# Job rows transposed by the transfers that load them, in place of TensorE transposes

## The chip, the core and the metric

The kernel runs on one core of one Trainium2 chip. The metric is the device time of one execution in microseconds (us).

## What is computed

One decoder block of a gated cross-attention model: masked attention of x (8 sequences of 256 tokens, 512 features) over a context, then a mixture of experts. The part that the change touches is the routed half of the mixture: each token goes to 2 of 8 experts, scaled by its score, and each expert is a gated two-layer network.

```python
routed = xt[token_idx]
routed = (routed.astype(jnp.float32) * scores_sorted[:, None]).astype(x.dtype)
xb = routed.astype(jnp.bfloat16)
for e in range(NUM_EXPERTS):
    h = jax.nn.silu(xb @ w1e.T) * (xb @ w3e.T)
    oe = (h @ w2e.T).astype(routed.dtype)
    out_r = out_r + jnp.where((expert_ids == e)[:, None], oe, 0.0)
hs = jax.nn.silu(xt @ shared_w1.T) * (xt @ shared_w3.T)
out = hs @ shared_w2.T
out = out.at[token_idx].add(out_r)
```

## The kernel before

Attention runs sequence by sequence. The engines' programs are written out by hand, in "units" u of a sequence b, and each engine runs its own list in that order, waiting on counting semaphores. While a sequence is attended, the projections of the next and the routing of an earlier one are put between its units as "items" (Q, K, V, W, X, G, R and so on). W is the output projection of attention: on TensorE it waits for `a_lo`, which GpSimd makes of values that SyncE's transfers bring (`load_values` and `load_r`, with `store_r` ahead of them).

Routed tokens are scattered by GpSimd (`send`) to rows of a DRAM table `xg_d`, region by region for each expert. A row holds 512 bfloat16 values and one float32, the score: 257 words, `ROW`. The table is filled in two phases (sequences 0 to 5, then 6 and 7), and each phase is worked off in "jobs" of 128 rows of one expert: 31 jobs and 15 jobs, `NJ` = 46. Which rows and which expert a job has is known only at run time: `job(k)` on SyncE and `expert(k)` on TensorE load it into a register (`value_load`).

The jobs go through a pipeline of steps. Steps 0 to 40 stand in the programs from unit 17 of the second last pass on, between the last attention items of sequence 7; the rest follows. In a step s:

- SyncE loads the rows of a job up to 7 steps ahead into one of `NX` = 8 buffers (`tile_in`, L579), each loaded again once `s_xT` and `s_hid` show it read. The first four loads stand in unit 12, ahead of the residual load (L546); four more stand at step 0, ahead of L528 (`load_values`) and L535 (`store_r`).
- TensorE turns job s+1 (`turn_in`, 4 transposes of 128x128, L1495), multiplies job s by w1 and w3 (`products`, 4 matmuls, L1513), loads the expert of s+1, turns the hidden values of job s-1 (`turn`, L1520) and multiplies job s-2 by w2 (`down_again`, L1530).
- VectorE copies job s+1 out of PSUM (`turned_in`, L1195), copies the turned hidden values (`turned`, L1200) and makes the hidden values of job s (`gated`, L1189). Between steps 3 and 4 it waits in `second_scores` (L1137) for a scatter of GpSimd.
- ScalarE applies silu to job s (L941), copies the result of job s-2 (L946) and issues its store to `og_d` (L951); three result buffers.

When all 31 jobs of the first phase have landed in `og_d`, GpSimd gathers the two expert results of each token, 24 gathers for 12 token tiles (`fetch`, L736). TensorE adds the pairs in steps 37 to 48 (`sums`), VectorE combines them with the rest, SyncE stores. When all 46 have landed, 8 more gathers follow, and the end.

Of the kernel before, what the change touches and what calls it, by code (L numbers as in the profile page):

```python
# [114 lines left out]
def build(nc, x, ctxT, bc_mask, bc_maskT, pad_mask, g_xattn, g_ffn, WqT, bq, WkT, bk, WvT, bv, WoT, bo,  # L115
          gateT, expert_bias, w13T, w2T, s1T, s2T, s3T, ident_in, out):
    with ExitStack() as ctx:
# [137 lines left out]

        flat = room[:, :, :].rearrange("p a n -> p (a n)")
        NX, NEAR = 8, 4
        xr_near = flat[:, 0:NEAR * ROW].rearrange("p (k n) -> p k n", k=NEAR)
        xT = flat[:, 1152:1152 + D].bitcast(BF16).rearrange("p (k c q) -> p k c q", k=2, c=DC)
        hid = flat[:, 1664:1664 + HID].bitcast(BF16).rearrange("p (k n) -> p k n", k=2)  # L260
        NO = 3
        pf = probs[:, :, :].rearrange("p a n -> p (a n)")
# [1 line left out]
        hidT = pf[:, 512:512 + HID].bitcast(BF16).rearrange("p (k c q) -> p k c q", k=2, c=HC)  # L264
        o_row = pf[:, 1024:1024 + NO * D // 2].bitcast(BF16).rearrange("p (k n) -> p k n", k=NO)
        twin = pf[:, 2048:2048 + NT * ROW].rearrange("p (t n) -> p t n", t=NT)
        xr_far = pf[:, 2564:2564 + (NX - NEAR) * ROW].rearrange("p (k n) -> p k n", k=NX - NEAR)
        k_first = pf[:, 0:2 * L].bitcast(F32R).rearrange("p (h q) -> p h q", h=2)

        def rows_of(k):  # L270
            k = k % NX
            return xr_near[:, k] if k < NEAR else xr_far[:, k - NEAR]

        def k_staged(b):
            return k_first if isinstance(b, int) and b == 0 else k_sg
# [2 lines left out]
        ps2 = [ctx.enter_context(nc.psum_tensor(f"ps2_{i}", [P, 2, L], F32)) for i in range(2)]  # L278
        psa = [ctx.enter_context(nc.psum_tensor(f"psa_{i}", [P, 512], F32)) for i in range(2)]
        psm = [ctx.enter_context(nc.psum_tensor(f"psm_{i}", [P, 512], F32)) for i in range(2)]  # L280
        ps_x = psa[0][:, 0:D // 2].bitcast(BF16).rearrange("p (c q) -> p c q", c=DC)
        ps_t = psa[1][:, 0:HID // 2].bitcast(BF16).rearrange("p (c q) -> p c q", c=HC)
        ps_h, ps_o = ps1, [ps[:, :, :].rearrange("p a q -> p (a q)") for ps in ps2]

# [67 lines left out]
        s_yw = sem("s_yw")  # L352
        s_yb = sem("s_yb")
        s_tin = [sem(f"s_tin{i}") for i in range(NX)]
        s_xT = sem("s_xT")
        s_xTc = sem("s_xTc")
        s_up = sem("s_up")
        s_sl = sem("s_sl")
        s_hid = sem("s_hid")
# [91 lines left out]
        def _(sp):  # L451
# [112 lines left out]
            def tile_in(k):  # L564
                if k == 0:
                    sp.wait_ge(s_spare, 32)
                    sp.wait_ge(s_vtmp, B)
                    sp.wait_ge(s_kw, 32 * B)
                    for i in range(2):
                        sp.wait_ge(s_qw[i], 64 * B)  # L570
                if k in (0, JOBS[0]):
                    p = phase(k)
                    sp.wait_ge(s_table, (TABLE + 1) * p + LISTED)
                    sp.wait_ge(s_pads, 16 * E * (p + 1))
                    for i in range(2):
                        sp.wait_ge(s_sent[i], 16 * NT * (SPLIT, B)[p])
                wait(sp, s_xT, k - NX + 1)
                wait(sp, s_hid, k - NX + 1)
                sp.dma_start(rows_of(k), xg_d.rearrange("(t p) n -> t p n", p=P)[job(k)]).then_inc(s_tin[k % NX], 16)  # L579

            def load_y(first, n):

# [294 lines left out]
        def _(act):  # L877
# [60 lines left out]
            def silu(k):  # L938
                act.wait_ge(s_up, k + 1)
                wait(act, s_hid, k - 1)  # L940
                act.activation(up[:, k % 2], ps_h[k % 2][:, 0, :], ACT.Silu, scale=rows_of(k)[:, ROW - 1:ROW]).then_inc(s_sl, 1)  # L941

            def result(k):
                act.wait_ge(s_dn, k + 1)
# [66 lines left out]
        def _(dve):  # L1011
# [174 lines left out]
            def gated(k):  # L1186
                dve.wait_ge(s_sl, k + 1)
                wait(dve, s_hT, k - 1)
                dve.scalar_tensor_tensor(hid[:, k % 2], ps_h[k % 2][:, 1, :], rows_of(k)[:, ROW - 1:ROW], up[:, k % 2],  # L1189
                                         ALU.mult, ALU.mult).then_inc(s_hid, 1)  # L1190

            def turned_in(k):
                dve.wait_ge(s_xT, k + 1)
                wait(dve, s_up, k - 1)
                dve.tensor_copy(xT[:, k % 2], ps_x).then_inc(s_xTc, 1)  # L1195

            def turned(k):
                dve.wait_ge(s_hT, k + 1)
# [11 lines left out]
                    .then_inc(s_sum, 1)  # L1210

            def step_of(s):
                if s == 0:
                    turned_in(0)
                if s + 1 < NJ:
                    turned_in(s + 1)
                if 0 <= s - 1 < NJ:
                    turned(s - 1)
                if s < NJ:
                    gated(s)  # L1220
                if 0 <= s - FIRST_SUM - 1 < SPLIT * NT:
                    combine(s - FIRST_SUM - 1)
# [136 lines left out]
        def _(pe):  # L1359
# [19 lines left out]
            def item(name, b, n, par, idx, bank=None):  # L1379
# [13 lines left out]
                elif name[0] == "V":  # L1393
                    for t in range(NT):
                        last = plain_mm(m[:, t * P:t * P + P], [c_raw[:, c, t * P:t * P + P] for c in range(DC)],
                                        [Wv[:, c * P:c * P + P] for c in range(DC)])
                elif name == "R":
                    if isinstance(b, int) and b == 0:
                        pe.wait_ge(s_iota, 5)
                    pe.wait_ge(s_rt, b * ROUTE + 15)  # L1400
                    for t in range(NT):
                        at = t * E
                        for j in range(t):
                            pe.matmul(m[:, at:at + E], ones[:, :], both[:, j, :], start=(j == 0), stop=False)
                        pe.matmul(m[:, at:at + E], earlier[:, :], both[:, t, :], start=(t == 0), stop=True)
                    at = NT * E
                    for j in range(NT):
                        last = pe.matmul(m[:, at:at + E], ones[:, :], both[:, j, :], start=(j == 0), stop=(j == NT - 1))
                elif name[0] == "Q":
                    pe.wait_ge(s_free, idx["T1"] + 1)  # L1410
                    last = split_mm(m[:, 0:L], cols(Wq, D, k * P, k * P + P), toks(x_hi, x_lo, 0, L))
                elif name[:2] == "MT":
                    pe.wait_ge(s_mx, b * UNITS + 8 * k + 8)
                    last = pe.transpose(m[0:65, 0:P], mx[:, k % 2, :], ident[:, :])
                elif name[0] == "W":
                    pe.wait_ge(s_alo, b * 2 + 2)
                    if isinstance(b, int) and b == 0:
                        pe.wait_ge(s_wlo, N_W[1])
                    last = split_mm(m[:, :], toks(a_hi, a_lo, k * P, k * P + P), cols(Wo, D, 0, D))
                elif name[0] == "G":  # L1420
                    pe.wait_ge(s_free, idx["X1"] + 1)
                    for t in range(NT):
                        at = 2 * t * E
                        for c in range(DC):
                            pe.matmul(m[:, at:at + 2 * E], x_hi[:, c, t * P:t * P + P],
                                      gate[:, c].rearrange("p h e -> p (h e)"), start=(c == 0), stop=False)
                            last = pe.matmul(m[:, at:at + E], x_lo[:, c, t * P:t * P + P], gate[:, c, hi], start=False,
                                             stop=(c == DC - 1))
                elif name[0] == "H":
                    if bank is None:  # L1430
                        pe.wait_ge(s_free, idx["X1"] + 1)
                    else:
                        pe.wait_ge((s_xTc, s_hTc)[k], NJ)
                    for i, w in enumerate((S1, S3)):
                        last = split_mm(m[:, i * L:i * L + L], cols(w, HID, k * P, k * P + P), toks(x_hi, x_lo, 0, L))
                elif name[0] == "D":
                    pe.wait_ge(s_glo, b * HC + HC)
                    last = split_mm(m[:, :], toks(g_hi, g_lo, k * P, k * P + P, HC), cols(S2, D, 0, D, HC))
# [45 lines left out]
                                         probs[:, slot, (j % 2) * L:(j % 2) * L + L], start=(kc == 0), stop=(kc == 1))  # L1484
                last.then_inc(s_pv, 1)

            def turn_in(k):
                pe.wait_ge(s_tin[k % NX], 16 * (k // NX) + 16)
                if k == 0:
                    pe.wait_ge(s_aev, B * G)  # L1490
                    pe.wait_ge(s_cprep, 5)
                wait(pe, s_xTc, k)
                got_x = rows_of(k)[:, 0:D // 2].bitcast(BF16)
                for c in range(DC):
                    last = pe.transpose(ps_x[:, c, :], got_x[:, c * P:c * P + P], ident_b[:, :])  # L1495
                last.then_inc(s_xT, 1)

            def expert(k):
                p = phase(k)
                if k in (0, JOBS[0]):  # L1500
# [4 lines left out]
            def products(k, e):  # L1505
                if k == 0:
                    pe.wait_ge(s_mx, B * UNITS)
                    pe.wait_ge(s_w13, 16 * E)
                pe.wait_ge(s_xTc, k + 1)
                wait(pe, s_hid, k - 1)  # L1510
                o = ps_h[k % 2][:, :, :].rearrange("p a n -> p (a n)")
                for c in range(DC):
                    last = pe.matmul(o, xT[:, k % 2, c, :], w13[:, e, c, :], start=(c == 0), stop=(c == DC - 1))  # L1513
                last.then_inc(s_up, 1)

            def turn(k):
# [36 lines left out]
            def program(masked):  # L1553
                experts = {}

                def step(s):
                    if s == 0:
                        turn_in(0)
                    if s + 1 < NJ:
                        turn_in(s + 1)  # L1560
                    if s == 0:
                        experts[0] = expert(0)
                    if s < NJ:
# [104 lines left out]
```

## Time and profile before

| | before |
|---|---|
| median of 3 runs | 683.67 us (670.56 to 689.35) |
| the profiled execution | 673.5 us, of which the span is 672.0 us |
| TensorE matmul busy | 588.5 us (88%) |
| VectorE busy | 430.0 us (64%) |
| ScalarE busy | 283.3 us (42%) |
| GpSimd busy | 186.4 us (28%) |
| mean granted TensorE clock | 0.899 |
| pipeline of jobs, first row transpose to last result | 529.2 to 651.5 us |

Busy shares are means over the whole span; the change touches only its last 146 us. In rows, PE is TensorE, PEld its weight load, DVE VectorE, ACT ScalarE, POOL GpSimd and SP SyncE; a q behind the name is the engine's sequencer, which issues DMAs.

### The profile page before, as it was taken

Reading aid. Unit: us, or ns where it says so; the run is one execution under the profiler, and the core shown is the slowest. Engines: PE = TensorE matmul, PEld = TensorE weight load, DVE = VectorE, ACT = ScalarE, POOL = GpSimd, SP = SyncE. Lnnn points to the kernel's source line nnn. Section 1 sums busy time; section 2 is a strip of 40 time slices with the busy share of each in tenths; the row PEclk is TensorE's granted clock in tenths of the full one; section 3 lists DMA queues with packets and bytes.
Section 4 is the critical chain, followed back from the end, with each engine's and each line's share of the span. In section 5 each row is a group of like instructions: output and inputs, shape, how many; then the busy total and the mean of one; then the engine's idle time right before and its main releaser. Section 6 shows DMA issues by size and latency. Waiting matters only on the chain.

```text
span 672.0 us, 14087 instructions
## 1 busy us (share of the span) xinstructions
PE 588.5 (88%) x3940; PEld 422.8 (63%) x3953; DVE 430.0 (64%) x1000; ACT 283.3 (42%) x569; POOL 186.4 (28%) x234
## 2 busy tenths in 40 slices
PE   2659899999989999999999999999899688889974
PEld 2637567777758776877776687776567345434452
DVE  4256676669755866586687768676953436755644
ACT  2103555454443543354444435444425434635430
POOL 7400003111330151024113401521460330220754
PEclk9868959999987998799988989998669689989989
DMA  5495555665654556166545645555751552695874
GB/s 190 97 236 169 146 134 182 185 143 157 203 135 108 184 177 150 42 211 177 138 119 170 168 123 183 187 107 142 157 138 40 166 174 72 198 274 162 276 239 156
DMA packets 76386, 107.75 MB, mean 160 GB/s; under 512 B 11320, under 2 KB 52920, under 8 KB 75704
## 3 DMA queue, kind: packets, MB, share of 16 engines
q1 hardware_dynamic: 62440, 84.15, 43.0%
q0 software_dynamic: 6144, 16.81, 11.1%
q10 hardware_dynamic: 7760, 6.27, 3.0%
q8 instruction: 22, 0.36, 0.2%
q14 instruction: 20, 0.16, 0.1%
HBM read 68.04 MB, written 44.92 MB: 168 GB/s over the span
## 4 chain that ended last, share of the span: by engine, by line
PE 44%; issue 18%; DMA 15%; DVE 8%; POOL 8%; ACT 3%; SPq 2%; ACTq 1%; POOLq 0%; DVEq 0%
PE psm L1365 18%; PE psa L1483 5%; PE ps L1451 5%; PE ps L1470 4%; POOL back L736 3%; PE psm L1376 3%; DMA og_d<-probs 3%; DMA q_d<-room 2%; PE ps L1513 2%; POOL a_dn L775 2%; DMA a_lo<-r_d 2%; PE ps L1530 2%; DMA back<-og_d,Wkv 2%; DVE mx L1311 2%; DMA x_n<-in_x 1%
## 5 line engine op out<-in xcount | busy, mean ns | idle before, releaser
L935 ACT ACTIVATE probs<-ps 128x512 f32<-128x512 f32 x256 | 148.2, 596 | 136.2 <-PE ps L1470 134.7
L1311 DVE TENSOR_REDUCE mx<-ps 128x2 f32<-128x512 f32 x256 | 173.0, 685 | 39.2 <-PE ps L1451 37.7
L1451 PE MATMUL ps<-kst,qst 65*128 65x256 f32 x512 | 126.9, 335 | 15.5 <-DVE mx L1311 12.9
L1451 PEld LDWEIGHTS ps<-kst,qst 65*128 65x128 f32 x512 | 97.0, 213 | 63.7 <-DVE mx L1311 32.4
L1470 PE MATMUL ps<-qst,kst 66*128 66x512 f32 x256 | 115.9, 455 | 7.4 <-ACT probs L935 7.1
L1483 PE MATMUL psa<-probs,v_st 128*32 128x256 f32 x1024 | 79.1, 433 | 0.0
L1470 PEld LDWEIGHTS ps<-qst,kst 66*128 66x128 f32 x256 | 52.5, 206 | 14.8 <-ACT probs L935 13.1
L775 POOL TENSOR_TENSOR a_dn<-a_dn,a_lo 128x512 f32<-128x512 f32 x16 | 20.4, 1275 | 131.1 <-DMA a_lo<-r_d 131.1
L1365 PE MATMUL psm<-x_hi,Wq 128*128 128x256 f32 x256 | 52.6, 290 | 2.6 <-DVE x_lo L1234 2.6
L1513 PE MATMUL ps<-w,room 128*128 x174 | 49.9, 408 | 1.2 <-DVE room L1195 0.7
L1483 PEld LDWEIGHTS psa<-probs,v_st 128*32 128x32 f32 x1024 | 29.0, 118 | 32.7 <-issue 20.5
L767 POOL COPY v_st<-v_tmp 128x64 f32<-128x64 f32 x32 | 8.1, 256 | 145.4 <-PE psa L1483 110.2
L1365 PEld LDWEIGHTS psm<-x_hi,Wq 128*128 128x128 f32 x256 | 42.6, 195 | 3.9 <-DVE x_lo L1234 3.9
L736 POOL DMA_INDIRECT back<-og_d,Wkv x32 | 30.5, 954 | 37.5 <-DMA og_d<-probs 28.7
L913 ACT ACTIVATE room<-psm,bq_c 128x256 fp32r<-128x256 f32 x32 | 15.2, 473 | 57.1 <-PE psm L1365 43.3
L724 POOL DMA_INDIRECT xg_d<-x_row,here x30 | 30.5, 1016 | 29.8 <-DVE here L1125 23.1
L1389 PE MATMUL psm<-ident,x_n 128*128 128x128 f32 x128 | 21.1, 292 | 18.2 <-DVE x_n L1070 9.5
L946 ACT ACTIVATE probs<-ps 128x512 bf16<-128x512 f32 x46 | 27.4, 596 | 22.9 <-PE ps L1530 16.0
L1365 PE MATMUL psm<-x_lo,Wq 128*128 128x256 f32 x128 | 36.7, 287 | 0.0
L1242 DVE SCALAR_TENSOR_TENSOR room<-psm,bq_c,room 128x256 fp32r<-128x256 f32 x32 | 15.4, 482 | 29.4 <-ACT room L913 28.8
L1365 PE MATMUL psm<-x_hi,S_hi 128*128 128x256 f32 x112 | 32.5, 290 | 0.3 <-DVE x_lo L1266 0.3
L1365 PE MATMUL psm<-x_hi,S_lo 128*128 128x256 f32 x112 | 32.4, 289 | 0.0
(196 smaller groups left out, 1107.3 us busy)
## 6 DMA issues: line engine op xcount, KB each, us to landing
qst<-q_d SPq DMA_DIRECT2D x32, 384.0 KB
q_d<-room SPq DMA_DIRECT2D x32, 256.0 KB, 2.4
a_d<-a_sb SPq DMA_DIRECT2D x32, 256.0 KB, 3.0
og_d<-probs ACTq DMA_DIRECT2D x46, 128.0 KB, 2.5
x_n<-in_x SPq DMA_DIRECT2D x8, 512.0 KB, 3.9
room<-in_ctxT SPq DMA_DIRECT2D x8, 512.0 KB, 6.4
q_d<-room SPq DMA_DIRECT2D x32, 128.0 KB, 3.8
a_dn<-a_d SPq DMA_DIRECT2D x16, 256.0 KB
```

The lines of the kernel that those rows point to most:

```text
L724: pool.indirect_dma_start(out=xg_d, out_offset=bass.IndirectOffsetOnAxis(ap=here[:, t, half:half + 1], axis=0), in_=rows[:, t, :], in_offs ...
L736: pool.indirect_dma_start(out=back[:, i % NG, k], out_offset=None, in_=og_d[i // (SPLIT * NT)], in_offset=bass.IndirectOffsetOnAxis(ap=the ...
L775: pool.tensor_tensor(half, half, a_lo[:, 2 * h:2 * h + 2, :].bitcast(F32), ALU.mult).then_inc(s_an, 1)
L935: act.activation(probs[:, v % 8, :], ps2[v % 2][:, :, :].rearrange("p h q -> p (h q)"), ACT.Exp, scale=HD ** -0.5).then_inc(s_exp, 1)
L946: act.activation(o_row[:, k % NO], ps_o[k % 2], ACT.Copy).then_inc(s_res, 1)
L1311: dve.tensor_reduce(mx[:, c % 2, 0:8 * NT].rearrange("p (h t) -> p h t", t=NT)[:, h:h + 2, w // 2], ps1[u % 2][:, :, :], AX_X, ALU.max)\
L1365: last = pe.matmul(outp, a[i][c], w[j][c], start=(c == 0 and i == j), stop=(c == n - 1 and i == lo))
L1389: last = pe.transpose(m[:, c * P:c * P + P], x_n[:, k, c * P:c * P + P], ident[:, :])
L1451: last = pe.matmul(o[:, i, :], qst[0:ROW_MAX, c, h, t * P:t * P + P], kst[0:ROW_MAX, c, g % 2, :], start=(i == 0 or not masked), stop=not ...
L1470: pe.matmul(o[:, :, :], kst[0:STACK, c, g % 2, kc * P:kc * P + P], qst[0:STACK, c, h:h + 2, :], start=not masked, stop=True).then_inc(s_p2, 1)
L1483: last = pe.matmul(o[32 * j:32 * j + 32, 0:L], v_st[:, kc, g, :], probs[:, slot, (j % 2) * L:(j % 2) * L + L], start=(kc == 0), stop=(kc = ...
L1513: last = pe.matmul(o, xT[:, k % 2, c, :], w13[:, e, c, :], start=(c == 0), stop=(c == DC - 1))
```

## The change

`tile_in` issues two transfers for a job. The first reads the 128 rows of 512 bfloat16 values and writes them transposed, as 4 blocks of 128x128, straight to the layout that `products` takes as its stationary operand. The second brings the scores: the last two words of each row, 8 bytes, to a small array `marks`. Both raise `s_tin` of the buffer by 16, so `products` waits for 32 a round. `turn_in` on TensorE and `turned_in` on VectorE are gone, and with them the semaphores `s_xT` and `s_xTc`, the PSUM view `ps_x` and the double buffer `xT`. A buffer is now free once `products` has read it (`s_up`), not once it was turned.

```diff
-        xr_near = flat[:, 0:NEAR * ROW].rearrange("p (k n) -> p k n", k=NEAR)
-        xT = flat[:, 1152:1152 + D].bitcast(BF16).rearrange("p (k c q) -> p k c q", k=2, c=DC)
+        xT_near = flat[:, 0:NEAR * D // 2].bitcast(BF16).rearrange("p (k c q) -> p k c q", k=NEAR, c=DC)
+        marks = flat[:, 1152:1152 + 2 * NX].rearrange("p (k n) -> p k n", k=NX)
...
-                wait(sp, s_xT, k - NX + 1)
+                wait(sp, s_up, k - NX + 1)
                 wait(sp, s_hid, k - NX + 1)
-                sp.dma_start(rows_of(k), xg_d.rearrange("(t p) n -> t p n", p=P)[job(k)]).then_inc(s_tin[k % NX], 16)
+                tile = xg_d.rearrange("(t p) n -> t p n", p=P)[job(k)]
+                sp.dma_start_transpose(out=xT_of(k), in_=tile[:, 0:D // 2].bitcast(BF16)).then_inc(s_tin[k % NX], 16)
+                sp.dma_start(marks[:, k % NX], tile[:, ROW - 2:ROW]).then_inc(s_tin[k % NX], 16)
...
-            def turned_in(k):
-                dve.wait_ge(s_xT, k + 1)
-                wait(dve, s_up, k - 1)
-                dve.tensor_copy(xT[:, k % 2], ps_x).then_inc(s_xTc, 1)
...
-            def turn_in(k):
-                pe.wait_ge(s_tin[k % NX], 16 * (k // NX) + 16)
...
-                for c in range(DC):
-                    last = pe.transpose(ps_x[:, c, :], got_x[:, c * P:c * P + P], ident_b[:, :])
-                last.then_inc(s_xT, 1)
...
-                pe.wait_ge(s_xTc, k + 1)
+                pe.wait_ge(s_tin[k % NX], 32 * (k // NX) + 32)
                 wait(pe, s_hid, k - 1)
                 o = ps_h[k % 2][:, :, :].rearrange("p a n -> p (a n)")
                 for c in range(DC):
-                    last = pe.matmul(o, xT[:, k % 2, c, :], w13[:, e, c, :], start=(c == 0), stop=(c == DC - 1))
+                    last = pe.matmul(o, xT_of(k)[:, c, :], w13[:, e, c, :], start=(c == 0), stop=(c == DC - 1))
```

`silu` and `gated` take their scale from `marks` in place of the last word of the row.

First place, SyncE's queue at the fourth row load (a job's tile number, a 257-word row per partition to `room`) and the residual load behind it. Before:

```order
L562 TENSOR_LOAD Wkv
L562 ISA x2
L579 ISA
L579 DMA room<-xg_d 128x257
L546 DMA x<-in_x 128x2x512
L521 DMA den<-a_sb 16x1x64 x2
L513 DMA a_d<-a_sb 128x2x256
```

The same place in the changed program:

```order
L562 TENSOR_LOAD Wkv
L562 ISA x2
L580 ISA
L580 DMA_TRANSPOSE room<-xg_d 128x4x128
L581 ISA
L581 DMA room<-xg_d 128x2
L546 DMA x<-in_x 128x2x512
L521 DMA den<-a_sb 16x1x64 x2
L513 DMA a_d<-a_sb 128x2x256
```

Each of the four row loads ahead of the residual load has become two issues and one more register instruction; the same holds for the four ahead of L528 and L535, and for the other 38.

Second place, TensorE's queue where a step ends and the next begins: the last matmul by w2 (L1530, in the changed program L1514), the row transposes (L1495) and the first products (L1513, now L1497). Before:

```order
L1530 ISA
L1530 MATMUL ps_0<-w,probs 128x512
L1495 MATMUL psa<-ident_b,probs 128x128 x4
L1513 ISA
L1513 MATMUL ps_1<-w,room 128x512
```

The same place in the changed program:

```order
L1514 ISA
L1514 MATMUL ps_0<-w,probs 128x512
L1497 ISA
L1497 MATMUL ps_1<-w,room 128x512
L1497 ISA
```

The four transposes are gone from every step, and nothing else stands in another order.

## Rows read from the trace of the kernel before

**Rows 1.** Chain that ended last, 520 to 672 us: start, us, what.

```profile
534.03 2.34 POOL x L786
...
537.94 5.58 DMA xg_d<-x_row,here
...
543.62 0.43 DVE room L1195
...
617.21 1.71 DMA og_d<-probs
...
619.71 1.01 POOL back L736
...
653.97 0.94 POOL back L736
```

**Rows 2.** Waits, 619 to 672 us: total, times, longest.

```profile
POOL back L736 <- DMA og_d<-probs: 28.7, 3, 23.9
POOL back L736 <- issue: 8.8, 29, 0.3
```

**Rows 3.** Timeline, PE: start, us, line, operation, [idle before <-releaser].

```profile
606.85 0.39 PE L1495 MATMUL psa<-ident_b,probs 128*128 128x128 bf16 x4
607.07 1.03 PE L1513 MATMUL ps<-w,room 128*128 x4
...
610.92 1.03 PE L1513 MATMUL ps<-w,room 128*128 x4
...
643.23 1.03 PE L1513 MATMUL ps<-w,room 128*128 x4
```

**Rows 4.** Timeline, SyncE's sequencer; several issues of a line are merged.

```profile
525.99 3.73 SPq L579 DMA_DIRECT2D room<-xg_d  x4
529.76 0.43 SPq L546 DMA_DIRECT2D x<-in_x  x1
...
532.99 3.70 SPq L579 DMA_DIRECT2D probs<-xg_d  x4
536.80 0.73 SPq L528 DMA_DIRECT2D a_dn<-a_d  x1
537.59 1.48 SPq L535 DMA_DIRECT2D r_d<-rden  x2
...
543.74 0.73 SPq L539 DMA_DIRECT2D a_lo<-r_d  x1
```

**Rows 5.** Timeline around the first W item, POOL and PE.

```profile
547.33 1.26 POOL L775 TENSOR_TENSOR a_dn<-a_dn,a_lo 128x512 f32<-128x512 f32 x1 [8.40 <-DMA a_lo<-r_d]
...
549.33 1.27 POOL L779 TENSOR_TENSOR a_lo<-a_dn,a_hi 128x512 fp32r<-128x512 f32 x1 [0.74 <-ACT a_hi L985]
...
551.04 0.58 PE L1365 MATMUL psm<-Wo_hi,a_hi 128*128 128x512 f32 x1
```

**Rows 6.** Source lines L579 and L535: issue time in ns min/median/max; landing.

```profile
L579 SPq DMA_DIRECT2D room<-xg_d x24: 337/338/379, 526.0 to 623.3; - x24
...
DMA to landing us min/median/max: 2.0/2.2/10.0
...
L535 SPq DMA_DIRECT2D r_d<-rden x2: 693/716/739, 537.6 to 538.4; - x2
```

**Rows 7.** DMA view: a queue of 604 to 619, an issue of 588 to 604, a queue of 3.5 to 10.

```profile
q1 hardware_dynamic: 1376, 1.27, 30.2%
...
xg_d<-Wkv POOLq DMA_DIRECT2D x8, 128.5 KB, 7.5
...
q10 hardware_dynamic: 572, 0.14, 9.5%
```

**Rows 8.** Busy time by stage, the last three columns PEclk, DMA share, GB/s.

```profile
544.00:552.00 8.00, 7.54 (x39) 4.27 (x41) 4.03 (x12) 3.71 (x7) 3.54 (x3) 0.79 0.46 142
...
588.00:604.00 16.00, 13.23 (x74) 6.22 (x74) 8.86 (x30) 5.88 (x12) 4.08 (x8) 0.89 0.98 287
604.00:619.00 15.00, 14.59 (x95) 7.34 (x96) 9.10 (x24) 8.99 (x17) 0.00 (x0) 1.00 0.53 156
```

**Rows 9.** Waits, 588 to 606 us, SyncE's sequencer.

```profile
SPq L397 <- DMA xg_d<-Wkv: 8.2, 1, 8.2
```

More of the change, by code:

```diff
@@ L266, in build, with xT_of, mark_of @@
         twin = pf[:, 2048:2048 + NT * ROW].rearrange("p (t n) -> p t n", t=NT)
-        xr_far = pf[:, 2564:2564 + (NX - NEAR) * ROW].rearrange("p (k n) -> p k n", k=NX - NEAR)
+        xT_far = pf[:, 2568:2568 + (NX - NEAR) * D // 2].bitcast(BF16).rearrange("p (k c q) -> p k c q", k=NX - NEAR, c=DC)
         k_first = pf[:, 0:2 * L].bitcast(F32R).rearrange("p (h q) -> p h q", h=2)
-        def rows_of(k):
+        def xT_of(k):
             k = k % NX
-            return xr_near[:, k] if k < NEAR else xr_far[:, k - NEAR]
+            return xT_near[:, k] if k < NEAR else xT_far[:, k - NEAR]
+        def mark_of(k):
+            return marks[:, k % NX, 1:2]
         def k_staged(b):
@@ L280, in build @@
         psm = [ctx.enter_context(nc.psum_tensor(f"psm_{i}", [P, 512], F32)) for i in range(2)]
-        ps_x = psa[0][:, 0:D // 2].bitcast(BF16).rearrange("p (c q) -> p c q", c=DC)
         ps_t = psa[1][:, 0:HID // 2].bitcast(BF16).rearrange("p (c q) -> p c q", c=HC)
@@ L354, in build @@
         s_tin = [sem(f"s_tin{i}") for i in range(NX)]
-        s_xT = sem("s_xT")
-        s_xTc = sem("s_xTc")
         s_up = sem("s_up")
@@ L940, in silu @@
                 wait(act, s_hid, k - 1)
-                act.activation(up[:, k % 2], ps_h[k % 2][:, 0, :], ACT.Silu, scale=rows_of(k)[:, ROW - 1:ROW]).then_inc(s_sl, 1)
+                act.activation(up[:, k % 2], ps_h[k % 2][:, 0, :], ACT.Silu, scale=mark_of(k)).then_inc(s_sl, 1)
             def result(k):
@@ L1188, in gated @@
                 wait(dve, s_hT, k - 1)
-                dve.scalar_tensor_tensor(hid[:, k % 2], ps_h[k % 2][:, 1, :], rows_of(k)[:, ROW - 1:ROW], up[:, k % 2],
+                dve.scalar_tensor_tensor(hid[:, k % 2], ps_h[k % 2][:, 1, :], mark_of(k), up[:, k % 2],
                                          ALU.mult, ALU.mult).then_inc(s_hid, 1)
-            def turned_in(k):
-                dve.wait_ge(s_xT, k + 1)
-                wait(dve, s_up, k - 1)
-                dve.tensor_copy(xT[:, k % 2], ps_x).then_inc(s_xTc, 1)
             def turned(k):
@@ L1212, in step_of @@
             def step_of(s):
[L1213 to L1216, printed above, removed]
                 if 0 <= s - 1 < NJ:
@@ L1432, in item @@
                     else:
-                        pe.wait_ge((s_xTc, s_hTc)[k], NJ)
+                        pe.wait_ge(s_hTc, NJ)
                     for i, w in enumerate((S1, S3)):
@@ L1485, in pv @@
                 last.then_inc(s_pv, 1)
-            def turn_in(k):
-                pe.wait_ge(s_tin[k % NX], 16 * (k // NX) + 16)
[L1489 to L1493, printed above, removed]
-                for c in range(DC):
-                    last = pe.transpose(ps_x[:, c, :], got_x[:, c * P:c * P + P], ident_b[:, :])
-                last.then_inc(s_xT, 1)
             def expert(k):
@@ L1508, in products @@
                     pe.wait_ge(s_w13, 16 * E)
-                pe.wait_ge(s_xTc, k + 1)
+                    pe.wait_ge(s_aev, B * G)
+                    pe.wait_ge(s_cprep, 5)
+                pe.wait_ge(s_tin[k % NX], 32 * (k // NX) + 32)
                 wait(pe, s_hid, k - 1)
@@ L1556, in step @@
                 def step(s):
[L1557 to L1560, printed above, removed]
                     if s == 0:
```

## The prediction

> **What bounds the kernel now.** I read the chain of waits first, for the last 150 us, since the change touches nothing ahead of the jobs. Its end is GpSimd's: the gathers start at 619.71, when the result of the 31st job has landed, and the last eight start at 653.97 [rows 1]. Between them GpSimd is paced by itself: a gather takes 0.95 us and 0.30 of issue, 1.25 us, two to a token tile, so a tile takes 2.5 us, more than a step of the jobs. The list of waits says the same from its side: GpSimd waited 28.7 us for stored results, 23.9 of them in one piece ahead of the first gather [rows 2]. From 619.7 to the end it is therefore nearly a fixed 52.3 us: TensorE stands in its sums for gathers, and jobs 31 to 45 run in their shadow. So the question is one number: **when does job 30's result land?**
>
> That depends on the 31 steps from 526 on. The timeline of TensorE shows a quiet stretch: row transposes at 606.85, products at 607.07, products two steps on at 610.92 [rows 3]. A step takes 3.85 / 2 = 1.93 us, and the transposes hold TensorE 607.07 - 606.85 = 0.22 us of it. TensorE is busy 14.59 of 15 us there, VectorE 9.10 and ScalarE 8.99 [rows 8]: TensorE paces it. But two other stretches are paced by something else. From 588 to 604 the DMA engines are busy 98% [rows 8]. And early on, the first W item starts on TensorE at 551.04, 0.44 us after GpSimd has finished `a_lo` (549.33 + 1.27 = 550.60); GpSimd had waited 8.40 us for the transfer behind it [rows 5]. The timeline of SyncE's sequencer shows who made that late: it issues without a gap four row loads, the residual load, four row loads, and only then L528 and L535 [rows 4]. L539, which brings `a_lo`, is issued at 543.74, once L535 has landed.
>
> **The change, part by part.**
>
> *Removed on TensorE:* 0.22 us a step at the full clock. Removing it counts only where TensorE paces: of 31 steps, the first 8 stand ahead of the W item, which waits for `a_lo`, and some 7 lie in the DMA stretch (16 us at little more than 2 us a step). That leaves 16 steps, 16 x 0.22 = 3.5 us gained. The bounds: all 31 give 6.8 us; none if another wait takes the place. The sequencer's loads of the expert number stay, so I take no more than the array's time.
>
> *Removed on VectorE:* a copy of 0.43 us a step [rows 1]. VectorE is busy 9.10 of 15 us [rows 8] and does not pace, and its wait for the scatter that ends at 543.5 stays and holds `gated` as it held the copy. Nothing, and below 1 us where it stood in the chain once.
>
> *Added on SyncE:* a row load now takes 1.13 us, (3.73 - 0.34) / 3 [rows 4], of which 0.34 is the issue [rows 6]; the rest is the register load. A second issue adds 0.34 and about 0.04 for its register instruction. The trace has no transposing transfer, so its issue is bounded: from below 0.34 (a plain load), from above 0.74 (L535, the slowest issue of SyncE in this stretch [rows 6]). I take 0.50, between them, since it writes four blocks a partition where the plain one writes one run. So each row load costs 0.38 + 0.16 = 0.54 us more (0.38 to 0.78), 1.67 us in all: under the step of 1.93, so SyncE doesn't pace the steps. But eight of them stand ahead of L535 with no idle time between: 8 x 0.54 = 4.3 us later (3.0 to 6.2), and with it L539, GpSimd's two operations, and `a_lo`, to 550.60 + 4.3 = 554.9. TensorE would otherwise be at W by 551 or sooner, so it stands, and the pipeline behind it moves by 4.3 - 0.44 = 3.9 us (2.6 to 5.8). Four of them stand ahead of the residual load too; its chain through L786 and the scatter [rows 1] moves by 2.2 us, inside the same 3.9. What is queued behind W on TensorE is everything: steps 8 on, and the routing of the last sequence.
>
> TensorE standing some microseconds has a second price: in 544 to 552, after it had stood until the copy of 543.62 [rows 1], its mean granted clock was 0.79 of 2.4 GHz [rows 8], so part of it ran at 1.2. I put nothing for it and keep 2 us for the range.
>
> *Moved to the DMA engines:* a row load is 128 packets of 1028 bytes. In the quiet stretch the queue's 1376 packets took 30.2% of 15 x 16 us, 53 ns each [rows 7], so 8 x 53 ns = 0.42 us on each of 16 engines. If the transposing one reads in pieces of 256 bytes (one row of one block), it has 512; 572 packets of about 245 bytes took 9.5% of 6.5 x 16 us, 17 ns each [rows 7], so 32 x 17 ns = 0.55 us, and the scores 8 x 17 = 0.14 us. That is 0.27 us a job more. It is covered where the DMA share is 0.53, and not in 588 to 604: four loads are issued there, and I put 1 us. That holds only if transposing costs nothing over the read. From below it is 0 (landing 2.2 us as now [rows 6]); from above I take the slowest transfer of this size, 7.5 us to land [rows 7], one behind the other.
>
> The Trainium skill, VectorE: DVE Perf Modes, section The three transpose paths, gives 1309 ns for a 128x128 bfloat16 block turned by a transfer and 390 ns for TensorE, which speaks against this change; four blocks in a row would be an estimated 5.2 us. Advanced Engine Details and Errata of the Trainium skill, section X-Bar Transpose (TRN2), says that such transfers are as fast as plain ones, by which the sum below stands. No row here shows either.
>
> *Latency* is covered: loads run up to 7 steps ahead, 13.5 us.
>
> **Sum** against the profiled execution (673.5 us, span 672.0): -3.5 + 3.9 + 1.0 = +1.4, call it 675. The gather tail does not change. The median of the runs is 683.67, 1.5% above that execution, and the runs lie from 670.56 to 689.35. A kernel that changed nothing would give something in between; I take 678.6, the mean of 673.5 and 683.67, and so **680 us**. The likeliest case's own range is 667 to 692. A measurement of this kernel can tell about 2%, 13.5 us, from no change.
>
> **The rivals.**
>
> *A: transposing transfers are slow and pace the jobs (slower).* They share one queue. Job 30's products are at 610.92, the first load at 525.99 [rows 3, 4]: 84.9 us for 31 jobs, 2.7 us each, before they bind at all. The second phase's 15 loads wait for padding rows until about 605 [rows 9] and have until 643.23, 2.5 us each. It costs 2% from (84.9 + 13.5) / 31 = 3.2 us a transfer. At 7.5 us one by one it would be 31 x 7.5 - 85 = 148 us more in the first phase alone. At 4 us: 31 x 4 - 85 = 39 and 15 x 4 - 38 = 22, so about 678.6 + 61 = 740. For it: every packet of 256 bytes must be turned, and rows begin at multiples of 1028 bytes. Against: 16 engines share it, and the plain load lands in 2.2 us [rows 6]. Chance 0.25. At the skill's 5.2 us (named above) it would be an estimated 76 + 40 = 116 us, about 795.
>
> *B: SyncE's issue is long (slower).* If one transposing issue takes T, a row load takes 0.79 + 0.38 + T; above T = 0.76 that passes the step of 1.93. At T = 1.5: `a_lo` later by 8 x 1.54 = 12.3 us, and then 16 steps at 2.67 in place of 1.93, 12 us: 673.5 + 12 + 12 + 1 = 698.5, about 703 as a median. It passes 2% from about T = 1.2. For it: the slowest SyncE issue already takes twice the fastest [rows 6]. Against: nothing on SyncE in this stretch takes more than 0.74. Chance 0.15.
>
> *C: a small gain.* If the issue costs 0.34 and L539 is not what W waits for, the loss is under 2.6 us and up to 6.8 come off: 668 to 671 against the profiled execution, 675 as a median. For it: TensorE is busiest. Against: the 0.44 us at W. Chance 0.14, all within 2%.
>
> *D: faster by over 2%.* The transposes are 31 x 0.22 = 6.8 us ahead of the gathers; it would need the copy's and the transposes' latencies too in nearly each step. Chance 0.04.
>
> *That the transfers are hidden and only TensorE's time goes* is C. The likeliest case has 0.42.
>
> **How the numbers follow.** Same: 0.42 + 0.14 = 0.56. Slower: A and B, 0.40. Faster: D, 0.04. The range runs from 666 (D left out) to 730, which takes in B and A up to some 3.8 us a transfer, and leaves 0.15 of A above.
>
> **What would show it.** The landing of the transposing load (2 to 3 us, not 5), its issue (about 0.5), L535 near 542 in place of 537.59, W at about 555 in place of 551.04, a step of 1.71 us in the quiet stretch, the first gather near 621, and 52 us from there to the end. It is wrong if products wait for their transfer in step after step (A), if SyncE's issue passes 0.8 (B), or if W comes at 551 (C).

## The result: slower by 3.7%, and SyncE's queue now holds up the jobs

| | before | changed |
|---|---|---|
| median of 4 runs | 680.25 us (670.56 to 689.35) | 698.98 us (696.73 to 699.55) |
| ratio, 95% interval | | 1.0369 (1.0278 to 1.0460) |
| profiled execution, span | 673.5, 672.0 us | 699.32, 697.8 us |
| TensorE matmul busy | 588.5 us | 589.0 us |
| VectorE busy | 430.0 us | 416.9 us |
| mean granted TensorE clock | 0.899 | 0.881 |

The median of the kernel before takes in one run more than the 3 known ahead of the prediction. All ratios leave out, for each kernel, the runs that lie more than 1.5% above its fastest, while the medians take in every run.

The two profiled executions start their first row load at different times (525.99 and 528.27 us), which the change can't cause. So stages are counted from that issue on in all that follows: to the first W item, to the first gather, to the end of the span. They are those of one profiled execution of each kernel, so a difference of a microsecond or two between kernels should not be leaned on.

| from the first row load to | first W item | first gather | end |
|---|---|---|---|
| before | 25.0 | 93.7 | 146.0 |
| changed | 36.0 | 110.2 | 169.5 |

Of the 23.5 us, 11.0 are lost ahead of W, 5.5 between W and the first gather, and 7.0 behind it. The last part is the one that the prediction held to be fixed (52.3 us, now 59.3).

The page of the changed kernel, chain of waits by engine, and its first queue:

```profile
PE 50%; DMA 15%; SPq 10%; DVE 9%; issue 9%; ACT 3%; POOL 3%; ACTq 1%; DVEq 0%; POOLq 0%
...
q1 hardware_dynamic: 87464, 84.18, 43.9%
```

SyncE's sequencer holds 10% of the chain of the whole span where it held 2% (the page of the kernel before). Its queue moves 87,464 packets in place of 62,440, but the time that they took is 43.9% of 697.8 us against 43.0% of 672.0: (306.3 - 289.0) x 16 / 46 = 6.0 us for all engines together and a job, 0.38 us on each of 16. That is little; whether it paces the jobs is what e2 tests.

The line of the transposing load, SyncE's sequencer (issue in ns, min/median/max), then the line of the second load and what waited for it:

```profile
L580 SPq DMA_TRANSPOSE room<-xg_d x24: 1210/1228/2477, 528.3 to 657.4; - x24
L580 SPq DMA_TRANSPOSE probs<-xg_d x22: 1210/1218/2439, 541.3 to 664.6; - x22
...
DMA to landing us min/median/max: 2.6/3.3/5.5
L581 SPq DMA_DIRECT2D room<-xg_d x46: 399/426/495, 529.8 to 666.0; - x46
...
  PE ps L1497: 20.3, 11
```

One issue takes 1.22 us, where a plain load took 0.34 [rows 6], and the small load behind it 0.43. It lands in 3.3 us, not much later than the plain one's 2.2 [rows 6]. The timeline of SyncE's sequencer, which answers to [rows 4]:

```profile
528.27 1.34 SPq L580 DMA_TRANSPOSE room<-xg_d  x1
529.83 0.40 SPq L581 DMA_DIRECT2D room<-xg_d  x1
530.99 1.25 SPq L580 DMA_TRANSPOSE room<-xg_d  x1
...
538.06 0.42 SPq L546 DMA_DIRECT2D x<-in_x  x1
...
552.26 1.47 SPq L535 DMA_DIRECT2D r_d<-rden  x2
...
556.97 0.73 SPq L539 DMA_DIRECT2D a_lo<-r_d  x1
...
649.00 1.21 SPq L580 DMA_TRANSPOSE room<-xg_d  x1
650.40 0.43 SPq L581 DMA_DIRECT2D room<-xg_d  x1
651.62 1.21 SPq L580 DMA_TRANSPOSE room<-xg_d  x1
```

From one transposing issue to the next it takes 651.62 - 649.00 = 2.62 us, against 1.13 before and a step of 1.93. L535 goes out 24.0 us after the first load in place of 11.6. TensorE now stands for loads, its timeline at W and late, and its waits:

```profile
563.54 0.40 PE L1504 MATMUL psa<-ident_b,room 128*128 128x128 bf16 x2 [9.68 <-DVE room L1191]
563.75 1.05 PE L1514 MATMUL ps<-w,probs 128*128 x2
564.23 0.99 PE L1358 MATMUL psm<-Wo_hi,a_hi 128*128 128x512 f32 x1
...
649.75 1.03 PE L1497 MATMUL ps<-w,probs 128*128 x4 [2.25 <-DMA room<-xg_d]
...
PE ps L1497 <- DMA room<-xg_d: 20.3, 11, 4.7
```

In the first row TensorE waits for VectorE, which waits for ScalarE, which stands in its list for `a_dn`, for 10.2 us: the late L539 reaches TensorE already one item ahead of W. The fourth shows the products of a job of the second phase waiting for their rows. The list of waits has 20.3 us of these in 11 pieces: 6.3 ahead of W, 4.9 between W and the first gather, 9.2 behind it. So the change removed work from an engine that had 0.22 us a step to give and put 1.5 us a job on a queue that had 0.8 to spare.

### The profile page after: what moved, and what is told of

It reads as the page before. It is cut to its first block, busy times and chain, and to the rows that moved or that the text cites. A ratio compares the mean times of both kernels' runs of the same rounds, so it can differ in the third digit from the quotient of the medians.

```text
span 697.8 us, 13689 instructions
## 1 busy us (share of the span) xinstructions
PE 589.0 (84%) x3769; PEld 416.5 (60%) x3769; DVE 416.9 (60%) x954; ACT 283.4 (41%) x569; POOL 186.1 (27%) x234
## 3 DMA queue, kind: packets, MB, share of 16 engines
q1 hardware_dynamic: 87464, 84.18, 43.9%
## 4 chain that ended last, share of the span: by engine, by line
PE 50%; DMA 15%; SPq 10%; DVE 9%; issue 9%; ACT 3%; POOL 3%; ACTq 1%; DVEq 0%; POOLq 0%
PE psm L1358 21%; PE ps L1444 6%; PE psa L1476 6%; PE ps L1463 5%; SPq L580 4%; PE psm L1369 4%; PE ps L1497 3%; DMA room<-xg_d 2%; PE psm L1382 2%; DMA a_lo<-r_d 2%; SPq L562 2%; DMA a_d<-a_sb 2%; DVE mx L1304 1%; DMA r_d<-rden 1%; PE ps L1514 1%
## 5 line engine op out<-in xcount | busy, mean ns | idle before, releaser
L1463 PEld LDWEIGHTS ps<-qst,kst 66*128 66x128 f32 x256 | 53.0, 208 | 12.6 <-ACT probs L937 10.7
L1358 PE MATMUL psm<-x_hi,Wq 128*128 128x256 f32 x256 | 54.3, 296 | 2.8 <-DVE x_lo L1227 2.5
L1476 PEld LDWEIGHTS psa<-probs,v_st 128*32 128x32 f32 x1024 | 28.6, 117 | 32.3 <-issue 20.3
L943 ACT ACTIVATE probs<-ps,room 128x256 f32<-128x256 f32 x46 | 21.8, 474 | 53.5 <-PE ps L1497 51.6
L1497 PE MATMUL ps<-w,room 128*128 x96 | 30.3, 449 | 14.6 <-DMA room<-xg_d 14.6
L1197 DVE COPY probs<-psa 128x256 bf16<-128x256 bf16 x46 | 13.4, 290 | 47.2 <-PE psa L1504 47.2
L1191 DVE SCALAR_TENSOR_TENSOR room<-ps,room,probs 128x256 bf16<-128x256 f32 x46 | 22.1, 480 | 25.7 <-ACT probs L943 24.5
```

The source lines that it names most:

```text
L1358: last = pe.matmul(outp, a[i][c], w[j][c], start=(c == 0 and i == j), stop=(c == n - 1 and i == lo))
L1463: pe.matmul(o[:, :, :], kst[0:STACK, c, g % 2, kc * P:kc * P + P], qst[0:STACK, c, h:h + 2, :], start=not masked, stop=True).then_inc(s_p2, 1)
L1476: last = pe.matmul(o[32 * j:32 * j + 32, 0:L], v_st[:, kc, g, :], probs[:, slot, (j % 2) * L:(j % 2) * L + L], start=(kc == 0), stop=(kc = ...
L1497: last = pe.matmul(o, xT_of(k)[:, c, :], w13[:, e, c, :], start=(c == 0), stop=(c == DC - 1))
```

## The experiments

Four questions: is it SyncE's issue, the transposing on the DMA engines, or the second load; what does the late W item count for; what was the removal on TensorE worth; and what would have let it show. Ratios are to the kernel before, on the same chip. The changed kernel was not timed again beside them, and the ratios' intervals reach 0.4 to 1.1% to either side, 3 to 7 us, so between the changed kernel and an experiment the stages of the traces tell more than the medians do. A kernel whose rows arrive unturned computes on untransposed rows; the amount of work is that of the others.

| kernel | to W | to first gather | to the end | median us | ratio (95%) |
|---|---|---|---|---|---|
| e1 plain copy | 28.8 | 101.9 | 153.4 | 681.44 | 1.013 (1.0045 to 1.0216) |
| e2 plain, long issue | 36.7 | 108.9 | 168.8 | 694.32 | 1.0339 (1.0267 to 1.041) |
| e3 second load once | 35.4 | 106.6 | 160.6 | 692.99 | 1.0299 (1.0232 to 1.0366) |
| e4 W inputs first | 32.5 | 110.9 | 169.1 | 696.7 | 1.0287 (1.0198 to 1.0377) |
| f1 before + second load | 28.4 | 102.8 | 156.6 | 682.9 | 1.012 (1.0068 to 1.0171) |
| f2 no turning at all | 25.0 | 95.5 | 146.8 | 673.42 | 0.9988 (0.9947 to 1.0028) |
| f3 the same, early y | 24.6 | 84.9 | 136.2 | 667.97 | 0.9896 (0.9804 to 0.9987) |
| f4 before, early y | 24.4 | 89.0 | 140.9 | 671.54 | 0.9925 (0.9871 to 0.9978) |
| g1 two half turns | 47.9 | 149.2 | 222.2 | 750.31 | 1.1103 (1.0996 to 1.121) |
| g2 changed, early y | 36.6 | 107.8 | 167.1 | 692.33 | 1.0249 (1.0188 to 1.0309) |

### e1, the same bytes unturned

```diff
-sp.dma_start_transpose(out=xT_of(k), in_=tile[:, 0:D // 2].bitcast(BF16))
+sp.dma_start(xT_of(k), tile[:, 0:D // 2].bitcast(BF16).rearrange("p (c q) -> p c q", c=DC))
```

> The changed kernel with the transposing load replaced by a plain one of the same bytes to the same place, so the rows arrive unturned (the routed experts then work on rows that are not transposed, the amount of work is the same). Theory S, SyncE's issue paces the jobs: the issue falls from 1.22 us to about 0.35, a job takes SyncE about 1.75 us in place of 2.6, below the step of 1.93. From the first row load to the end it takes 146 to 150 us (before 146.0, changed 169.5), and the time is that of the kernel before within 4 us. Rival M, the second transfer (its landing or its issue) is what costs: at least 10 of the 23 us stay.

16.1 of the 23.5 us are gone (153.4 against 169.5), so the transposing transfer, not the second load, is what costs most. They are 7.2 us ahead of W, 1.1 between W and the first gather and 7.8 behind it. But 153.4 lies above the 146 to 150 of theory S, and the median is 7.7 us above that of the kernel before where 4 were allowed. 7.4 us more than before stay, 3.8 of them at W.

Between W and the first gather the short issues of e1 bring next to nothing: 73.1 us against 74.2 in the changed kernel and 68.7 before. TensorE hardly waits for rows any more, but ScalarE waits longer for its stores, 9.2 us against 5.2 in the changed kernel and 6.0 before:

```profile
ACT probs L948 <- DMA og_d<-probs: 9.2, 5, 4.3
...
PE ps L1497 <- DMA room<-xg_d: 0.7, 2, 0.5
```

So the long issue is shown to cost what is lost ahead of W and behind the first gather. In the stretch between, another wait takes its place when it is shortened.

### e2, a long issue without a transposition

```diff
+for i in range(2):
+    sp.dma_start(spare[:, i, k % NX], tile[:, ROW - 2:ROW]).then_inc(s_tin[k % NX], 16)
```

> As e1_plain_copy, with two more 8-byte-a-row transfers a job to spare words, so that SyncE issues for about as long as with the transposing load (0.35 + 3 x 0.42 in place of 1.22 + 0.42) and nothing is transposed. Theory S: the 2.6 us a job are back, and with them most of the loss, 165 to 175 us from the first row load to the end. Rival X, the transposing itself holds the DMA engines or lands late: the time stays within 4 us of e1_plain_copy.

This is the run that decides. SyncE's sequencer in it, late in the pipeline, from one job's row load to those of the next two:

```profile
642.81 0.34 SPq L581 DMA_DIRECT2D probs<-xg_d  x1
643.34 0.33 SPq L582 DMA_DIRECT2D room<-xg_d  x1
643.77 0.88 SPq L584 DMA_DIRECT2D room<-xg_d  x2
645.48 0.34 SPq L581 DMA_DIRECT2D room<-xg_d  x1
...
648.13 0.34 SPq L581 DMA_DIRECT2D room<-xg_d  x1
```

A job takes SyncE 645.48 - 642.81 = 2.67 and then 2.65 us, as in the changed kernel, with nothing turned, and the end is at 168.8 us against 169.5. Stage by stage it is 36.7, 72.2 and 59.9 us against 36.0, 74.2 and 59.3. Rival X falls: turning the rows on the DMA engines costs little here, and the time that SyncE spends on issuing costs most of the loss. The medians are 4.7 us apart, with ratios whose intervals overlap, so some microseconds for the turning itself are not excluded.

### e3, the second load for the first 8 jobs only

```diff
-sp.dma_start(marks[:, k % NX], tile[:, ROW - 2:ROW]).then_inc(s_tin[k % NX], 16)
+if k < NX:
+    sp.dma_start(marks[:, k % NX], tile[:, ROW - 2:ROW]).then_inc(s_tin[k % NX], 16)
```

> The changed kernel with the score transfer issued for the first 8 jobs only (later jobs use stale scores, which is the part left out). Theory S: from job 8 on SyncE needs 2.63 - 0.48 = 2.15 us a job, so 38 x 0.48 = 18 us come off its queue and 12 to 17 off the time; the first 8 jobs and the late W item stay. Theory M: nearly all 23 us come back, below 150 us from the first row load to the end. Rival X: no more than 3 us come off.

8.9 us come off to the end (6.0 by the medians), fewer than the 12 to 17 expected of S, more than X allows. The order of the theories holds, the size doesn't. The list of waits suggests where the rest went.

```profile
ACT probs L949 <- DMA og_d<-probs: 10.1, 5, 3.9
```

ScalarE, whose three result buffers wait for their stores, waits 10.1 us here and 5.2 in the changed kernel. A faster SyncE seems to run the jobs into the stretch where the DMA engines are full; f3 and f4 take that stretch away.

### e4, the inputs of W ahead of half of the row loads

```diff
+{4: 1, 5: 1, 6: 2, 7: 2, 8: 2}.get(k, 0)   # the step at which SyncE loads the rows of job k, at the earliest
...
 if u == 16 and prev:
     load_residual(b - 1)
+    if isinstance(b, int) and b == B:
+        for k in (2, 3):
+            tile_in(k)
```

> The changed kernel with SyncE's order changed alone: the residual load after two row loads in place of four, and L528, L535 after four in place of eight (jobs 4 and 5 behind them, 6 to 8 behind L539). Theory S: the first W item comes some 7 us earlier after the first row load (35.9 us now), but SyncE's queue stays as long, so the time falls by no more than 3 us. Rival L, the late W item is a loss of its own that adds to the rest: 6 to 9 us come off the time.

`a_lo` is ready 5.7 us earlier (30.0 us after the first load, 35.7 in the changed kernel), but W comes only 3.5 us earlier, where some 7 were expected: TensorE now waits ahead of it for the rows of jobs 4, 6 and 7 (6.32, 1.72 and 0.42 us). The end moves by 0.4 us (169.1), the median by 2.3. As S has it, what is gained at W is not kept: the way from W to the first gather takes 78.4 us in place of 74.2, with SyncE's queue as long as it was.

### f1 and f2, each half of the change by itself

f1 is the kernel before with the second load added:

```diff
-sp.dma_start(rows_of(k), xg_d.rearrange("(t p) n -> t p n", p=P)[job(k)]).then_inc(s_tin[k % NX], 16)
+tile = xg_d.rearrange("(t p) n -> t p n", p=P)[job(k)]
+sp.dma_start(rows_of(k), tile).then_inc(s_tin[k % NX], 16)
+sp.dma_start(marks[:, k % NX], tile[:, ROW - 2:ROW]).then_inc(s_tin[k % NX], 16)
```

> The kernel before, transposes on TensorE and all, with the second, 8-byte-a-row transfer of each job added. It differs from e1_plain_copy only by the row transposes and their copies. Theory P, TensorE paces and removing its transposes is worth the 3.5 us of the prediction: from the first row load to the end 156 to 158 us, against 153.4 in e1_plain_copy. Rival Q, the stretch in which the DMA engines are full takes that gain back (the three result buffers wait for their stores): 152 to 155 us. Both: the first W item at 28 to 30 us, as in e1_plain_copy (28.8; before 25.0).

f2 is e1 with the scores loaded once for all:

```diff
-sp.dma_start(marks[:, k % NX], tile[:, ROW - 2:ROW]).then_inc(s_tin[k % NX], 16)
+if k == 0:
+    sp.dma_start(marks, tile[:, ROW - 2:ROW].unsqueeze(1).broadcast_to([P, NX, 2])).then_inc(s_tin[0], 16)
```

> The kernel e1_plain_copy with the scores of the first tile loaded once for all buffers in place of one transfer a job (left out: the transposition and the later scores). SyncE issues what it did before the change, plus one transfer; TensorE and VectorE have no row transposes. It is the whole gain that the change could bring. Theory P: 142 to 143.5 us from the first row load to the end (before 146.0). Rival Q: 145 to 147 us.

f1 against e1 tells little by itself. At the first gather they stand at 102.8 and 101.9, at the end at 156.6 and 153.4; 156.6 lies in the range of P. But the ratios are 1.012 and 1.013, which shows no gain at all. f2 is clearer. Here SyncE issues what it did before, W comes at 25.0 as before, and TensorE and VectorE turn no rows. It is the most that the change could bring, and it brings nothing: 146.8 us to the end against 146.0, ratio 0.9988 (0.9947 to 1.0028). The 3.5 us of P would be 0.5%, at the very edge of that interval; what decides against P is the trace. From W to the first gather f2 takes 70.5 us where the kernel before took 68.7, and ScalarE waits 10.7 us for stores in place of 6.0:

```profile
ACT probs L949 <- DMA og_d<-probs: 10.7, 5, 3.8
```

P falls for the kernel as it is.

### f3 and f4, the full DMA stretch taken away

```diff
-Y_AT = (14, 18, 22, FIRST_SUM)
+Y_AT = (6, 8, 10, FIRST_SUM)
```

> As f2_no_turning_at_all, with the three 1 MB loads of the shared result issued at steps 6, 8 and 10 in place of 14, 18 and 22, away from the padding writes. Rival Q: ScalarE's waits for stores of results fall from over 6 us to under 2, and 5 to 8 us come off against f2. Theory P: within 2 us of f2.

> The kernel before with those three loads at steps 6, 8 and 10 and nothing else. If Q is right the DMA stretch cost the kernel before about 6 us (its waits of ScalarE for stores), and 3 to 6 us come off: 140 to 143 us from the first row load to the end, time 0.5 to 0.9% below before. Theory P: no change, 144 to 148.

Busy time by stage, 590 to 606 us, first f2, then f3 (the last columns are PEclk, DMA share and GB/s):

```profile
590.00:606.00 16.00, 10.01 (x40) 3.98 (x40) 4.81 (x17) 4.29 (x8) 2.47 (x5) 0.79 0.95 263
```

```profile
590.00:606.00 16.00, 14.72 (x71) 6.15 (x70) 7.44 (x24) 9.46 (x18) 1.72 (x4) 1.00 0.70 195
```

With the three 1 MB loads out of the way the DMA share falls from 0.95 to 0.70, TensorE is busy 14.72 of 16 us in place of 10.01, and its clock stays at 2.4 GHz. Then the steps run at the pace that the prediction gave them. f3's TensorE:

```profile
600.94 1.03 PE L1498 MATMUL ps<-w,probs 128*128 x4
...
602.68 1.03 PE L1498 MATMUL ps<-w,probs 128*128 x4
...
604.42 1.03 PE L1498 MATMUL ps<-w,probs 128*128 x4
```

(604.42 - 600.94) / 2 = 1.74 us a step, where 1.71 was forecast and 1.93 measured with the transposes. f3 against f4 is now the price of the row transposes and their copies: 84.9 against 89.0 at the first gather, 4.1 us, and 136.2 against 140.9 at the end. The medians are 3.6 us apart, but the intervals of the two ratios overlap, so the 4 us rest on the two traces. Against f2, f3 gains 10.6 us by stages and 5.5 by medians, where 5 to 8 were expected, and ScalarE's wait for stores is no longer in its list. ScalarE's wait for stores falls from 6.0 us before to 0.6 in f4:

```profile
ACT probs L946 <- DMA og_d<-probs: 0.6, 1, 0.6
```

f4 computes the whole and is faster than the kernel before by 0.75% (0.9925, 0.9871 to 0.9978), with one line changed: less than 2%, but with an interval clear of 1.

### g1, the price of an issue

```diff
-sp.dma_start_transpose(out=xT_of(k), in_=tile[:, 0:D // 2].bitcast(BF16))
+for h in range(2):
+    sp.dma_start_transpose(out=xT_of(k)[:, 2 * h:2 * h + 2], in_=tile[:, h * D // 4:(h + 1) * D // 4].bitcast(BF16))
```

> The changed kernel with each transposing load made as two, of two 128x128 blocks each: the same bytes, the issue price asked for. If an issue has a price of its own whatever its size (theory S1), SyncE issues 2 x 1.2 us a job, about 3.9 us in all, and the time grows by 46 x 1.2 = 55 us, to 745 to 760. If the price is one of blocks (S2), two issues take about 0.6 to 0.8 each, and the time stays within 15 us of the changed kernel. Rival X, the transposing on the DMA engines sets the pace: no change, since the same blocks are turned.

```profile
L581 SPq DMA_TRANSPOSE room<-xg_d x48: 1167/1195/2280, 530.8 to 713.5; - x48
```

An issue of two blocks takes 1.195 us, one of four 1.22. Twice the issues with the same bytes put the median of its two runs at 750.31 us, 51.3 above the changed kernel, and S1 had said 55. It is also the strongest sign that the queue sets the pace: 46 more issues make 54 us, and 51.3 of them are paid.

### g2 and g3, early y elsewhere

g2 is the changed kernel with the line of f4.

> The changed kernel with the three 1 MB loads at steps 6, 8 and 10. Theory S: SyncE's queue sets the pace and stays as long, so no more than 4 us come off (165 to 170 us from the first row load to the end, 169.5 now). Rival Q alone (the full DMA engines are what makes it slow, as in the kernel before): 6 to 10 us come off.

2.4 us come off to the end, where the same line brought 5.1 in the kernel before. The medians fall by 6.7 us, which by itself would fit rival Q; but the intervals of the ratios overlap (1.0188 to 1.0309, and 1.0278 to 1.0460), and 4.7 us of the difference between the two traces lie ahead of the first row load, where this line changes nothing. What the trace of g2 shows is which wait is left. ScalarE's wait for stores is down to 1.5 us, and TensorE's wait for rows stays:

```profile
PE ps L1497 <- DMA room<-xg_d: 21.3, 18, 4.6
```

From W to the first gather it takes 71.2 us, against 64.6 in f4. So in that stretch the changed kernel stands close under two limits, the stores and SyncE's queue. Taking away one of them alone brings 1.1 us (e1) or 3.0 (g2).

g3 is f4 with the order of e4.

> The kernel before with the early 1 MB loads and with the inputs of the W item ahead of half of the row loads (the order of e4_w_inputs_first). SyncE does not pace here, so the earlier W should count where it did not in e4: the first W item 2 to 4 us earlier after the first row load than the 24.4 of f4_before_early_y, and 0 to 3 us off its 141.0 to the end. If TensorE's own earlier work is what W waits for, nothing changes.

Its ratio is 0.9916 (0.9864 to 0.9967), from 5 of its 12 runs, and can't be told from that of f4. In its profiled execution, which took 676.52 us, W comes at 26.0 us and the end at 145.8, so nothing in it bears out the 2 to 4 us expected at W. There GpSimd gets `a_lo`'s transfer 2.1 us sooner than in f4 (18.9 us after the first load, against 21.0), but then waits 4.4 us for ScalarE in place of 0.7. The order brings nothing that can be told.

## Why the prediction was wrong

It said 680 us, no change that can be told, and gave slower by over 2% a chance of 0.40. The measured time lies in its range, but its likeliest case is not what happened. Point by point:

- **What bounds the kernel now: mostly right.** The row loads ahead of L535 do set W, and a change that moved W's inputs by 11 us moved W by 11. The gathers' pace does fix the tail where jobs keep up: 51.5 us from the first gather to the end in e1, 51.3 in f2, 51.3 in f3, and 52.3 before (53.8 in f1). In the changed kernel it is 59.3, since jobs 31 to 45 now come at 2.62 us each and no longer run in the gathers' shadow. The prediction checked the steps against SyncE only for the case that it took.
- **The step that failed: the issue of the transposing load.** It was bounded at 0.34 to 0.74 us and taken at 0.50; it is 1.22, above both ends. The upper end was the slowest issue of a plain transfer in one stretch of the trace. No row of it said anything about another kind of instruction, so it was no bound. With this term went the sentence that SyncE doesn't pace the steps. The second issue was taken at 0.34 and is 0.43 behind a transposing one.
- **What followed from it.** 1.67 us a job was said to stay under the step of 1.93, and is 2.62. Eight loads ahead of W were to cost 4.3 us, and cost 8 x (2.62 - 1.13) = 11.9, of which 11.0 arrive at W. Rival B was this mechanism, with a chance of 0.15. At its own T = 1.22 its formula gives 0.79 + 0.38 + 1.22 = 2.39 us a job, 8 x 1.26 = 10.1 us at W and 16 x 0.46 = 7.4 behind, 673.5 + 10 + 7 + 1 = 692; the profiled execution took 699. What it left out is the 7.0 us of the second phase, and its nearness is in part luck: it puts 7.4 us between W and the first gather, where 5.5 were lost, and e1 loses 4.4 there with short issues. B also said that 2% is passed from about T = 1.2; by its own formula it is passed from about 1.0.
- **The gain of 3.5 us on TensorE: right in size, wrong that it would be kept.** f3 against f4 puts it near 4.1 us, at 1.74 us a step, with the copies of VectorE in it. In the kernel as it was, f2 shows that it comes to nothing: the steps reach the full DMA stretch sooner and wait there for their stores. The prediction took 7 steps out for that stretch, but let the gain of the steps ahead of it pass through.
- **The DMA engines: right in the main.** 0.27 us a job was said, 0.38 is measured, and it does not pace. Rival A is refuted by e2. The 1 us put for the full DMA stretch was not measured by itself; with the second load, e1 and f1 lose 4.4 and 5.7 us between W and the first gather. The landing was to be 2 to 3 us and is 3.3. By the rule of the Trainium skill (VectorE: DVE Perf Modes, The three transpose paths) four blocks in a row would have taken an estimated 5.2 us; they don't add up like that here, with 3.3 for four blocks and 2.5 for two in g1. By the other rule of the Trainium skill (Advanced Engine Details and Errata, X-Bar Transpose (TRN2)) such transfers are as fast as plain ones. e2 agrees as far as the time of the kernel goes, but the landing is longer, 3.3 us against 2.1 in e1.
- **TensorE standing** was given up to 2 us for the clock. In the changed kernel the mean granted clock from the first load to W was 0.74, as it was in the kernel before, but over 36 us in place of 25:

```profile
528.00:564.00 36.00, 16.87 (x73) 6.53 (x66) 6.28 (x21) 8.99 (x17) 9.46 (x7) 0.74 0.42 110
```

  Behind W it was 0.87 up to the first gather and 0.87 from there to the end, where the kernel before had 0.95 and 0.94. In e2, which waits as long, it was 0.91 and 0.92. No run separates its price.

What stays open: e1 ends 6.6 us behind f2 with only the second load between them, and f1 10.6 behind the kernel before. Some 3.5 of these arise ahead of W, where eight issues were added. Between W and the first gather it is 2.6 and 5.7 us more, and why is not shown: ScalarE's waits for stores differ there from run to run (9.2 us in e1, 9.5 in f1, 10.7 in f2).

## What to carry to other kernels

When work moves from an engine to a transfer, the queue that issues it is the first thing to price, with its time for a job set against the time of a step; if no row shows that kind of transfer, measure its issue before the rest, as the slowest issue of another kind is no upper bound. Count everything queued behind the moved issues, and every stage whose work was covered before, up to the end. And before an engine is relieved, ask what its faster steps run into: here the 4 us were only to be had after three large loads had been moved by one line, which alone brought about as much.

## What the runs showed of the hardware

- Issuing a transposing load of 128x512 bfloat16 values from SyncE takes 1.22 us, against 0.34 for a plain load of the same bytes, and 1.195 us for half of it: from two blocks to four the price hardly grows.
- The same load lands in 3.3 us (median) against 2.1 in e1, and adds 0.38 us a job to each DMA engine, together with the small load. Some 0.30 of that come with the turning, as e1's first queue took 43.0% of 680.8 us.
- A load of 8 bytes a row takes 0.43 us to issue behind a transposing load and 0.33 behind a plain one (e1).
